# One state in four fed to the scan by ScalarE and transposes, D·x moved to VectorE, and dt sent through DRAM in 16-byte pieces

## The chip, the cores and the metric

The kernel runs on one core of a Trainium2 chip. The metric is device time in microseconds, the median of repeated runs. Inside one core five engines work side by side, each through its own instruction stream: TensorE (PE; PEld is its weight load), VectorE (DVE), ScalarE (ACT), GpSimd (POOL) and SyncE (SP, which here only issues DMAs). They meet through semaphores alone.

## The reference

A Mamba block with its layer norm, a second layer norm over the residual, then an FFN whose inputs and weights are rounded block by block to FP4, and a last layer norm. All in float32; x is 4 x 1024 x 128, so 4 sequences of 1024 tokens; inner width DI = 256, 16 states, 4 conv taps, FFN width 352.

```python
xz = x @ in_proj_w.T + in_proj_b;  x_main, z = split(xz)
xc = silu(causal_conv4(x_main) + conv_b)
ssm = xc @ x_proj_w.T + x_proj_b          # per token: B (16), C (16), dt (1)
delta = softplus(ssm[..., -1:]);  A = -exp(A_log)
def step(h, ts):                          # one token, h is (DI, 16)
    dA  = exp(A[None] * dt[:, :, None])
    dBx = dt[:, :, None] * B_t[:, None, :] * x_t[:, :, None]
    h = dA * h + dBx
    y = einsum('bdn,bn->bd', h, C_t) + D * x_t
y = (y * silu(z)) @ out_proj_w.T + out_proj_b
r = layernorm(x + layernorm(y + x) * ln_gamma + ln_beta)
out = layernorm(r + fp4_linear(silu(fp4_linear(r, w_gate)) * fp4_linear(r, w_up), w_down))
```

## The kernel before, in words

The work is cut into 8 halves of a sequence, 512 tokens each (HALF = 512, made of CH = 4 chunks of 128 tokens). The 256 inner channels are BLKS = 2 blocks of 128 partitions. A *tile* is one state of one half, so there are 16 tiles a half and 128 in all; a tile is numbered j = 16 g + n.

The main loop runs over steps s = 1 to 8, each with 32 slots u = 0 to 31, two slots (the two channel blocks) for each tile. In step s the scan works on half g = s - 1. The same slots carry, written out by hand for each engine, the stages of neighbouring halves: the conv and z projection of half `early` = s + 1, the ssm projection and dt of half f = s, gating, out projection and first norms of half e = s - 2, the FFN of e2 = s - 3 and its output of e3 = s - 4. No planner chooses the order: each engine runs what its `if u == ...` lines say, and waits on semaphores.

Per tile: ScalarE writes dA = exp(A·dt) (`exp_dA`, L692), three tiles ahead and into a ring of five. TensorE writes dBx into PSUM (`place_dbx`, L1349): GpSimd has laid dt·B of each token on the diagonal of a 128x128 matrix (`select_B`, L476, one affine_select for a group of GROUP = 4 states), and x by token times that matrix gives dt·B·x by channel; four matmuls a slot, one a chunk. VectorE runs the recurrence as one tensor_tensor_scan of 512 tokens a slot (`scan`, L991). GpSimd multiplies the states by C (`times_C`, L487), which it finds spread over all partitions by DMA (`load_C`), in a ring of four (hc). TensorE adds the 16 products into y_ps by transposes that accumulate (`sum_states`, L1372), beginning in slot 11. Before that, in slots 9 and 10, `start_y` (L1365) opens y_ps with D·x: 8 matmuls with a diagonal matrix D_diag.

`place_dbx` of slot u waits for the scan of slot u - 2 (it shares the PSUM bank). `sum_states` of tile n waits for hc of tile n; `times_C` of tile j waits until the sum of tile j - 4 has freed the ring. `start_y` waits for the gating of the half before, which still reads y_ps.

Around slots 8 to 16 the projections of half f pass through ScalarE in a chain: `drain_rows` (u = 9, L658), silu of z and of the FFN gate (u = 10, with a table load before and one after), `drain_ssm` (u = 11, L664 to L673, with a table load before its logarithm and one after it for the next exp), `drain_x_tok` (u = 13 and 15, L679). `softplus` on GpSimd (k = 8) then makes dt by token. SyncE writes dt to DRAM in token order, single elements of 4 bytes, and reads it back spread over all partitions (`spread_dt`, L356 and L361); the exps of the next half need it from slot 26 on (`dt_rep`, two buffers). Half 0 gets its dt another way, by a matmul.

SyncE's own order in a step is: last C group of g, store of the output, x for the epilogue, store of C, first C group of f, x for the front, second C group, dt out and in, third C group. A DMA that waits holds back those behind it.

After the loop comes a tail of about 65 us with the gating of the last half (`gate`, L1008), its projections and FFN.

```python
before, odd = (N * (s - 1) + (u - 5) // 2, (u - 5) % 2)
if g is not None and u in (9, 10):
    start_y(g, u - 9)
if g is not None and 11 <= u < 17:
    sum_states(N * g + u - 11, 0); sum_states(N * g + u - 11, 1)
if g is not None and u >= 17:
    sum_states(before, odd)
```

Of the kernel before, what the change touches and what calls it, by code (L numbers as in the profile page):

```python
# [25 lines left out]
def mamba_fp4_ffn_kernel(  # L26
# [45 lines left out]
    SEL_RING = 2  # L72

# [3 lines left out]
    with ExitStack() as ctx:  # L77
# [25 lines left out]
        D_diag = sb("D_diag", [P, BLKS, P])  # L103
# [6 lines left out]
        xc = sb("xc", [P, 2, BLKS, HALF])  # L110
# [4 lines left out]
        dt_rep = sb("dt_rep", [P, 2, HALF])  # L115
# [7 lines left out]
        sel_B = sb("sel_B", [P, SEL_RING, GROUP * CH, P])  # L123
        C_rep = sb("C_rep", [P, N, HALF])
# [79 lines left out]
        C_loaded = [sem(f"C_loaded{q}") for q in range(GROUPS)]  # L204
# [26 lines left out]
        dt_loaded = sem("dt_loaded")  # L231
        dt_diag_ready = sem("dt_diag_ready")
# [6 lines left out]
        sel_ready = sem("sel_ready")  # L239
        dbx_placed = sem("dbx_placed")  # L240
# [42 lines left out]
        SET_XPROJ, SET_Z, SET_DVE = 18, 19, 23  # L283
# [44 lines left out]
        def _(sp):  # L328
# [16 lines left out]
            def load_C(f, q):  # L345
                if q == 0:
                    sp.wait_ge(C_stored, 16 * (f + 1))
                if f > 0:
                    sp.wait_ge(hc_ready, N * (f - 1) + GROUP * (q + 1))
                sp.dma_start(C_rep[:, GROUP * q:GROUP * (q + 1), :].rearrange("p n t -> p (n t)"),  # L350
                             C_dram[f:f + 1, GROUP * q * HALF:GROUP * (q + 1) * HALF].partition_broadcast(P))\
                    .then_inc(C_loaded[q], 16)
# [72 lines left out]
        def _(pool):  # L425
# [42 lines left out]
            def select_B(g, q):  # L468
# [4 lines left out]
                if turn >= SEL_RING:  # L473
                    pool.wait_ge(dbx_placed, 2 * GROUP * (turn - SEL_RING + 1))
                b = Bdt_tok[:, g % 2, GROUP * q:GROUP * (q + 1), :].rearrange("p n c -> p (n c)")
                G.affine_select(out=sel_B[:, turn % SEL_RING, :, :], in_=b.unsqueeze(2).broadcast_to([P, GROUP * CH, P]),  # L476
                                compare_op=ALU.is_equal, fill=0.0, base=0, pattern=[[0, GROUP * CH], [-1, P]],
                                channel_multiplier=1).then_inc(sel_ready, 1)

            def times_C(j):  # L480
                g, n = j // N, j % N
                if n % GROUP == 0:
                    pool.wait_ge(C_loaded[n // GROUP], 16 * (g + 1))
                if j >= HC_RING:
# [4 lines left out]
                                C_rep[:, n:n + 1, :].broadcast_to([P, BLKS, HALF]), ALU.mult).then_inc(hc_ready, 1)  # L489
# [122 lines left out]
        def _(act):  # L612
# [1052 lines left out]
```

## Time and profile before

| what | value |
|---|---|
| runs, median (lowest to highest) | 657.39 us (656.99 to 658.1), 3 runs |
| the profiled execution | 657.68 us, span 656.0 us |
| PE busy | 603.3 us, 92% |
| POOL busy | 488.8 us, 75% |
| DVE busy | 472.2 us, 72% |
| ACT busy | 381.4 us, 58% |
| PE granted clock, mean | 0.977 |

The first scan starts at 30.7 us, the first scans of the following halves at 97.8, 162.6, 233.8, 307.0, 379.9, 453.1 and 522.8 us, and the last scan ends at 591.3 us. In a view of windows each column gives busy us and, in brackets, the number of instructions. In a timeline a row gives start, duration, engine, line, operation, output<-inputs and shape, how many were merged, and in square brackets the idle time ahead of it with what ended it. A float32 matmul leaves two records, a float32 transpose one, so "x8" is four matmuls or eight transposes. A record lasts longer than the spacing to the next one, since TensorE overlaps them; costs are read from the distance of starts.

### The profile page before, as it was taken

The page shows a single profiled execution, that of the slowest core. Times are in us where ns is not written, and L with a number is a line of the kernel's source. Part 1 is how long each engine was busy: PE and PEld are TensorE (multiplying, and loading weights), DVE is VectorE, ACT ScalarE, POOL GpSimd, SP SyncE. Part 2 cuts the span into 40 slices and gives each one's busy share as a digit, 9 for nine tenths or more (in the row PEclk, how much of TensorE's full clock was granted, in tenths as well). Part 3 has the DMA queues.
Part 4 walks back from the last instruction along what each step waited for, and adds up shares of the span by engine and source line. Part 5 has one row for each costly group of instructions (what it writes and reads, how often), then busy time and mean ns, then how long its engine had stood idle before and what let it go on. Part 6 is the DMA issues. An engine that isn't in the chain of part 4 may idle for free.

```text
span 656.0 us, 11013 instructions
## 1 busy us (share of the span) xinstructions
PE 603.3 (92%) x4272; PEld 503.5 (77%) x4272; DVE 472.2 (72%) x705; ACT 381.4 (58%) x645; POOL 488.8 (75%) x362
## 2 busy tenths in 40 slices
PE   6799999999999999999999999999997899889164
PEld 3468887987888887978798888979797789786143
DVE  3499878678569866897669856896669856992833
ACT  2666464846584748747584848656693547234242
POOL 1266878687769975998869975997869977995433
PEclk9899999999999999999999999999999999999597
DMA  3612311222104210332022210321021211000000
GB/s 93 247 43 68 94 68 65 84 83 79 65 19 145 81 65 16 107 105 87 28 80 85 81 65 18 138 90 65 17 83 64 81 65 33 1 1 17 0 16 16
DMA packets 24546, 43.65 MB, mean 67 GB/s; under 512 B 5570, under 2 KB 19374, under 8 KB 20398
## 3 DMA queue, kind: packets, MB, share of 16 engines
q1 hardware_dynamic: 24494, 42.96, 19.5%
q8 instruction: 33, 0.54, 0.4%
q14 instruction: 19, 0.16, 0.1%
HBM read 40.58 MB, written 2.37 MB: 65 GB/s over the span
## 4 chain that ended last, share of the span: by engine, by line
PE 67%; POOL 13%; issue 8%; DVE 7%; DMA 3%; ACT 2%; SPq 0%; POOLq 0%; ACTq 0%; DVEq 0%
PE dbx_ps L1349 25%; PE y_ps L1372 10%; POOL hc L487 6%; PE f_ps L1268 5%; PE gr_ps L1421 4%; PE f_ps L1451 2%; DVE hs L991 2%; PE y_ps L1365 2%; POOL ff_h L531 2%; PE f_ps L1314 2%; DMA dt_dram<-dt_tok 1%; PE f_ps L1303 1%; PE gr_ps L1402 1%; DMA dt_rep<-dt_dram 1%; PE gr_ps L1389 1%
## 5 line engine op out<-in xcount | busy, mean ns | idle before, releaser
L487 POOL TENSOR_TENSOR hc<-hs,C_rep 128x1024 f32<-128x1024 f32 x128 | 303.3, 2372 | 94.9 <-DVE hs L991 56.7
L1349 PEld LDWEIGHTS dbx_ps<-sel_B,x_tok 128*128 128x128 f32 x2048 | 254.9, 192 | 62.8 <-issue 35.6
L1349 PE MATMUL dbx_ps<-sel_B,x_tok 128*128 128x128 f32 x2048 | 275.7, 278 | 11.1 <-DVE hs L991 9.7
L991 DVE TENSOR_TENSOR_SCAN hs<-dA,h_last,dbx_ps 128x512 f32<-128x512 f32 x128 | 162.6, 1273 | 65.5 <-PE dbx_ps L1349 62.4
L991 DVE TENSOR_TENSOR_SCAN hs<-dA,dbx_ps 128x512 f32<-128x512 f32 x128 | 155.2, 1214 | 64.1 <-PE dbx_ps L1349 61.4
L692 ACT ACTIVATE dA<-dt_rep,A_neg 128x512 f32<-128x512 f32 x256 | 172.4, 715 | 48.7 <-DVE hs L991 28.0
L1372 PE MATMUL y_ps<-ident,hc 128*128 128x128 f32 x1024 | 145.8, 273 | 0.2 <-POOL hc L487 0.2
L1372 PEld LDWEIGHTS y_ps<-ident,hc 128*128 128x128 f32 x1024 | 118.6, 141 | 1.3 <-POOL hc L487 0.6
L476 POOL TENSOR_SCALAR_AFFINE_SELECT sel_B<-Bdt_tok 128x2048 f32<-128x2048 f32 x32 | 65.1, 2036 | 0.1
L1268 PE MATMUL f_ps<-xT,conv_wT 128*128 128x512 f32 x112 | 57.9, 603 | 0.0
L732 ACT ACTIVATE ff_q<-gr_ps 128x352 f32<-128x352 f32 x24 | 11.1, 463 | 52.6 <-PE gr_ps L1421 52.6
L1421 PE MATMUL gr_ps<-ffn_wT,x1qT 128*128 128x352 f32 x96 | 32.4, 460 | 0.0
L692 ACT ACT_TABLE_LOAD x22 | 28.2, 1283 | 0.4
L636 ACT ACTIVATE xc<-f_ps,conv_bias 128x512 f32<-128x512 f32 x6 | 4.1, 687 | 31.5 <-PE f_ps L1272 31.5
L499 POOL TENSOR_SCALAR var_eps<-mv 128x4 f32<-128x4 f32 (+1 forms) x25 | 5.8, 234 | 19.7 <-DVE mv L1018 15.4
L1421 PEld LDWEIGHTS gr_ps<-ffn_wT,x1qT 128*128 128x128 f32 x96 | 16.4, 191 | 5.1
L531 POOL TENSOR_TENSOR ff_h<-ff_h,ff_q 128x704 f32<-128x704 f32 x12 | 20.2, 1682 | 0.0
L452 POOL TENSOR_SCALAR sp_low<-sp_exp 128x4 f32<-128x4 f32 x8 | 2.1, 264 | 22.2 <-ACT sp_log L673 21.7
L1268 PEld LDWEIGHTS f_ps<-xT,conv_wT 128*128 128x128 f32 x112 | 17.4, 194 | 1.5 <-issue 1.4
L507 POOL TENSOR_TENSOR rstd<-var_eps,minus_half 128x4 f32<-128x4 f32 (+1 forms) x17 | 17.0, 1003 | 1.4
L1451 PE MATMUL f_ps<-down_wT,ff_n_hqT 128*128 128x128 f32 x144 | 18.0, 275 | 0.0
L713 ACT ACTIVATE x_ring<-y_tok,shift,rstd 128x128 f32<-128x128 f32 x32 | 13.2, 482 | 7.1 <-POOL shift L509 7.0
(239 smaller groups left out, 738.7 us busy)
## 6 DMA issues: line engine op xcount, KB each, us to landing
C_rep<-C_dram SPq DMA_DIRECT2D x32, 1024.0 KB, 4.7
x_front<-in_L_attn_x_dram SPq DMA_DIRECT2D x8, 256.0 KB, 2.8
x_epi<-in_L_attn_x_dram SPq DMA_DIRECT2D x8, 256.0 KB, 2.9
dt_rep<-dt_dram SPq DMA_DIRECT2D x7, 256.0 KB, 4.9
out_dram<-out_sb SPq DMA_DIRECT2D x7, 256.0 KB, 2.3
hs<-in_L_attn_in_proj_w_dram SPq DMA_DIRECT2D x1, 256.0 KB, 2.9
C_dram<-ssm_rows SPq DMA_DIRECT2D x8, 32.0 KB, 2.6
out_dram<-out_sb SPq DMA_DIRECT2D x2, 128.0 KB, 1.8
```

The costliest lines, as they stand in the source:

```text
L476: G.affine_select(out=sel_B[:, turn % SEL_RING, :, :], in_=b.unsqueeze(2).broadcast_to([P, GROUP * CH, P]), compare_op=ALU.is_equal, fill= ...
L487: G.tensor_tensor(hc[:, j % HC_RING, :, :], hs[:, j % H_RING, :].rearrange("p (m t) -> p m t", m=BLKS), C_rep[:, n:n + 1, :].broadcast_to( ...
L507: link(G.tensor_tensor(rstd[:, n, a:z], var_eps[:, n, a:z], minus_half[:, a:z], ALU.pow))
L531: G.tensor_tensor(v, v, ff_q[:, 2 * i:2 * i + 2, :], ALU.mult).then_inc(hidden_ready, 1)
L692: A.activation(dA[:, j % DA_RING, m, :], dt_rep[:, g % 2, :], ACT.Exp, scale=A_neg[:, m, n:n + 1]).then_inc(dA_ready, 1)
L713: last = A.activation(to[:, c * P:(c + 1) * P], r[:, c * P:(c + 1) * P], ACT.Identity, scale=rstd[:, n, c:c + 1], bias=shift[:, n, c:c + 1])
L991: V.tensor_tensor_scan(h, dA[:, j % DA_RING, m, :], dbx_ps[:, m, :], first, ALU.mult, ALU.add)\
L1268: T.matmul(conv_bank(f, m), conv_wT[:, m, tap, :], xT[:, at:at + HALF], start=(tap == 0), stop=False, skip_group_check=True)
L1349: last = T.matmul(dbx_ps[:, m, c * P:(c + 1) * P], x_tok[:, g % 2, c, m * P:(m + 1) * P], sel_B[:, j // GROUP % SEL_RING, n % GROUP * CH + ...
L1372: last = T.matmul(y_slice(c, m), hc[:, j % HC_RING, m, c * P:(c + 1) * P], ident[:, :], is_transpose=True, start=False, stop=(j % N == N - ...
L1421: last = T.matmul(g_ps[:, n, 0:FF], x1qT[:, c * P:(c + 1) * P], ffn_wT[:, n * FF:(n + 1) * FF], start=True, stop=True)
L1451: last = T.matmul(f_ps[:, c * P:(c + 1) * P], hqT[0:w, c, j * P:(j + 1) * P], down_wT[0:w, j, :], start=False, stop=(j == FC - 1), skip_gr ...
```

## The change

- **Three states of four by the diagonal matrices, the fourth another way.** `select_B` writes 12 instead of 16 chunks (SELECTED = 3). For the states 3, 7, 11 and 15 ScalarE multiplies x by token with dt·B (`dbx_by_token`, four activations of 128x256, in the slots u with u % 8 in 1 to 4), and `place_dbx` then transposes the product: four transposes a slot instead of four matmuls.
- **D·x by VectorE.** `start_y` and D_diag go. The first `sum_states` of a half opens the PSUM accumulation and takes over the wait for the gating. VectorE adds D·x in place (`skip_x`, two operations of 128x512 in slot 7), and `gate` moves to slot 8. xc is kept in a ring of three.
- **C in a ring of three groups** instead of four; the DMAs are moved in SyncE's order.
- **dt.** The store to DRAM keeps each partition's four values together (16 bytes); the spread copy lands in dt_raw in that order, and one activation a half (`order_dt`, u = 25) puts it in token order into dt_rep, which has a single buffer.

```diff
+    SELECTED = GROUP - 1
+    C_RING = 3
+    XC_RING = 3
...
-                if f > 0:
-                    sp.wait_ge(hc_ready, N * (f - 1) + GROUP * (q + 1))
...
+                turn = GROUPS * f + q
+                at = GROUP * (turn % C_RING)
+                if turn >= C_RING:
+                    sp.wait_ge(hc_ready, GROUP * (turn - C_RING + 1))
...
+            def store_dt(f):
+
+                sp.wait_ge(dt_chain, 4 * (f + 1))
+                sp.dma_start(dt_dram[f:f + 1, :].rearrange("a (p c) -> p (a c)", p=P), dt_tok[:, :]).then_inc(dt_stored, 16)
 
             def spread_dt(f):
-                sp.wait_ge(dt_chain, 4 * (f + 1))
-                sp.dma_start(dt_dram[f:f + 1, :].rearrange("a (c p) -> p (a c)", p=P), dt_tok[:, :],
-                             allow_slow_non_contiguous=True).then_inc(dt_stored, 16)
                 sp.wait_ge(dt_stored, 16 * f)
                 if f >= 2:
-                    sp.wait_ge(dA_ready, BLKS * N * (f - 1))
-                sp.dma_start(dt_rep[:, f % 2, :], dt_dram[f:f + 1, :].partition_broadcast(P)).then_inc(dt_loaded, 16)
+                    sp.wait_ge(dt_ordered, f - 1)
+                sp.dma_start(dt_raw[:, :], dt_dram[f:f + 1, :].partition_broadcast(P)).then_inc(dt_loaded, 16)
...
-                if g is not None:
-                    load_C(g, GROUPS - 1)
+                if g is not None and g > 0:
+                    load_C(g, 2)
                 if e3 is not None:
                     store(e3)
+                if g is not None:
+                    load_C(g, 3)
+                if f is not None:
+                    store_C(f)
                 if e is not None and e + 1 < HALVES:
                     load_x_epi(e + 1)
-                if f is not None:
-                    store_C(f)
-                    load_C(f, 0)
...
                 if f is not None:
+                    store_dt(f)
+                    load_C(f, 0)
+                    spread_dt(f)
                     load_C(f, 1)
-                    spread_dt(f)
-                    load_C(f, 2)
...
+            def order_dt(f):
+
+                act.wait_ge(dt_loaded, 16 * f)
+                act.wait_ge(dA_ready, BLKS * N * f)
+                A.activation(dt_rep[:, :].rearrange("p (c t) -> p c t", c=CH),
+                             dt_raw[:, :].rearrange("p (t c) -> p c t", c=CH), ACT.Copy).then_inc(dt_ordered, 1)
...
+            def dbx_by_token(g, q, c):
+
+                n = GROUP * q + SELECTED
+                if c == 0:
+                    act.wait_ge(Bdt_ready, g + 1)
+                    if q == 0:
+                        act.wait_ge(x_tok_ready, 2 * (g + 1))
+                    if N * g + n >= GROUP:
+                        act.wait_ge(dbx_placed, 2 * (N * g + n - GROUP + 1))
+                last = A.activation(dbx_tok[:, c, :], x_tok[:, g % 2, c, :], ACT.Copy,
+                                    scale=Bdt_tok[:, g % 2, n, c:c + 1])
+                if c == CH - 1:
+                    last.then_inc(dbx_tok_ready, 1)
...
+                    if g is not None and u % (2 * GROUP) in (1, 2, 3, 4):
+                        dbx_by_token(g, u // (2 * GROUP), u % (2 * GROUP) - 1)
...
+            def skip_x(e, m):
+
+                if m == 0:
+                    dve.wait_ge(y_turned, e + 1)
+                link(V.scalar_tensor_tensor(y_ps[:, m, :], xc[:, e % XC_RING, m, :], columns[:, 6 + m:7 + m], y_ps[:, m, :],
+                                            ALU.mult, ALU.add))
...
+                if n % GROUP == SELECTED:
+                    pe.wait_ge(dbx_tok_ready, j // GROUP + 1)
                 for c in range(CH):
-                    last = T.matmul(dbx_ps[:, m, c * P:(c + 1) * P], x_tok[:, g % 2, c, m * P:(m + 1) * P],
-                                    sel_B[:, j // GROUP % SEL_RING, n % GROUP * CH + c, :], start=True, stop=True)
+                    if n % GROUP == SELECTED:
+                        last = T.transpose(dbx_ps[:, m, c * P:(c + 1) * P], dbx_tok[:, c, m * P:(m + 1) * P], ident[:, :])
+                    else:
+                        last = T.matmul(dbx_ps[:, m, c * P:(c + 1) * P], x_tok[:, g % 2, c, m * P:(m + 1) * P],
+                                        sel_B[:, j // GROUP % SEL_RING, n % GROUP * CH + c, :], start=True, stop=True)
...
-                    if g is not None and u in (9, 10):
-                        start_y(g, u - 9)
```

## Rows read from the trace of the kernel before

**Rows 1.** The page's chain that ended last: shares of the span, by engine.
```profile
PE 67%; POOL 13%; issue 8%; DVE 7%; DMA 3%; ACT 2%; SPq 0%; POOLq 0%; ACTq 0%; DVEq 0%
```
**Rows 2.** Windows: stretch, its length, busy us of PE, PEld, DVE, ACT, POOL, clock.
```profile
307.00:379.90 72.90, 72.90 (x532) 61.74 (x531) 53.86 (x80) 47.79 (x83) 60.31 (x44) 1.00 0.23 74
266.50:294.40 27.90, 27.90 (x203) 23.48 (x202) 27.18 (x47) 14.62 (x24) 26.76 (x24) 1.00 0.32 106
36.90:58.70 21.80, 21.27 (x131) 15.15 (x130) 21.74 (x20) 12.29 (x21) 14.51 (x7) 1.00 0.15 51
497.80:525.50 27.70, 22.36 (x176) 19.59 (x176) 24.70 (x33) 12.95 (x24) 27.13 (x20) 1.00 0.25 81
554.80:591.40 36.60, 31.35 (x255) 28.27 (x253) 36.27 (x57) 11.80 (x20) 35.07 (x24) 1.00 0.02 5
618.30:628.50 10.20, 7.90 (x39) 6.41 (x40) 3.14 (x5) 2.37 (x5) 2.73 (x3) 0.61 0.00 0
```
**Rows 3.** Timeline of PE, slots 9 to 14 of half 3.
```profile
255.63 1.16 PE L1349 MATMUL dbx_ps<-sel_B,x_tok 128*128 128x128 f32 x8
256.62 1.06 PE L1365 MATMUL y_ps<-D_diag,xc 128*128 128x128 f32 x8
257.51 1.06 PE L1349 MATMUL dbx_ps<-sel_B,x_tok 128*128 128x128 f32 x8
...
265.18 0.60 PE L1333 MATMUL f_ps<-ident,xc 128*128 128x128 f32 x4
265.62 1.06 PE L1349 MATMUL dbx_ps<-sel_B,x_tok 128*128 128x128 f32 x8
266.51 1.04 PE L1372 MATMUL y_ps<-ident,hc 128*128 128x128 f32 x8
267.38 1.06 PE L1349 MATMUL dbx_ps<-sel_B,x_tok 128*128 128x128 f32 x8
```
**Rows 4.** Timeline of ACT over the same slots.
```profile
255.73 0.68 ACT L658 ACTIVATE ssm_rows<-f_ps,ssm_bias 33x512 f32<-33x512 f32 x1 [1.02 <-PE f_ps L1314]
...
264.98 1.28 ACT L692 ACT_TABLE_LOAD   x1
266.27 1.34 ACT L692 ACTIVATE dA<-dt_rep,A_neg 128x512 f32<-128x512 f32 x2
```
**Rows 5.** Groups by line and form: shapes, count, busy us, mean ns, idle before.
```profile
L692 ACT ACTIVATE dA<-dt_rep,A_neg 128x512 f32<-128x512 f32 x256 | 172.4, 715 | 48.7 <-DVE hs L991 28.0 <-DMA dt_rep<-dt_dram 17.7 <-DVE dt_rep L935 2.7
L713 ACT ACTIVATE x_ring<-y_tok,shift,rstd 128x128 f32<-128x128 f32 x32 | 13.2, 482 | 7.1 <-POOL shift L509 7.0
L1061 DVE SCALAR_TENSOR_TENSOR y_tok<-gr_ps,y_tok 128x512 f32<-128x512 f32 x8 | 5.3, 668 | 0.0
L476 POOL TENSOR_SCALAR_AFFINE_SELECT sel_B<-Bdt_tok 128x2048 f32<-128x2048 f32 x32 | 65.1, 2036 | 0.1
```
**Rows 6.** Timelines of POOL, SyncE, ACT and PE in half 3.
```profile
263.12 2.36 POOL L487 TENSOR_TENSOR hc<-hs,C_rep 128x1024 f32<-128x1024 f32 x1 [5.50 <-PE y_ps L1372]
278.99 0.36 SPq L356 DMA_DIRECT2D dt_dram<-dt_tok  x1
288.53 0.33 SPq L361 DMA_DIRECT2D dt_rep<-dt_dram  x1
293.73 0.72 ACT L692 ACTIVATE dA<-dt_rep,A_neg 128x512 f32<-128x512 f32 x1 [2.78 <-DMA dt_rep<-dt_dram]
296.51 1.13 PE L1303 MATMUL f_ps<-xT,z_wT 128*128 128x512 f32 x2 [0.28 <-ACT xc L640]
```
**Rows 7.** The page's DMA issues: KB each, median us to landing.
```profile
C_dram<-ssm_rows SPq DMA_DIRECT2D x8, 32.0 KB, 2.6
```
**Rows 8.** Timelines of DVE in the tail and of POOL at the start.
```profile
603.08 1.29 DVE L1008 TENSOR_TENSOR gate_z<-y_ps,gate_z 128x512 f32<-128x512 f32 x2 [6.59 <-PE y_ps L1380]
606.86 0.89 DVE L1163 TENSOR_REDUCE hs<-ff_h 128x44 f32<-128x704 f32 x1 [1.70 <-POOL ff_h L578]
26.68 2.01 POOL L476 TENSOR_SCALAR_AFFINE_SELECT sel_B<-Bdt_tok 128x2048 f32<-128x2048 f32 x1
```

More of the change, by code:

```diff
@@ L114, in mamba_fp4_ffn_kernel @@
         x_tok = sb("x_tok", [P, 2, CH, DI])
-        dt_rep = sb("dt_rep", [P, 2, HALF])
+        dt_raw = sb("dt_raw", [P, HALF])
+        dt_rep = sb("dt_rep", [P, HALF])
         Bdt_tok = sb("Bdt_tok", [P, 2, N, CH])
@@ L203, in mamba_fp4_ffn_kernel @@
         C_stored = sem("C_stored")
-        C_loaded = [sem(f"C_loaded{q}") for q in range(GROUPS)]
+        C_loaded = [sem(f"C_loaded{q}") for q in range(C_RING)]
         stored = sem("stored")
@@ L630, in silu_conv_at_once @@
                     act.wait_ge(conv_filled, BLKS * f + m + 1)
-                    A.activation(xc[:, f % 2, m, :], r_ps if m else f_ps[:, :], ACT.Silu, bias=conv_bias[:, m:m + 1])\
+                    A.activation(xc[:, f % XC_RING, m, :], r_ps if m else f_ps[:, :], ACT.Silu, bias=conv_bias[:, m:m + 1])\
                         .then_inc(xc_ready, 1)
@@ L688, in exp_dA @@
                     elif n == 0:
[L689 removed]
+                        act.wait_ge(dt_ordered, g)
                     if j >= DA_RING:
                         act.wait_ge(scanned, 2 * (j - DA_RING + 1))
[L692 removed]
+                A.activation(dA[:, j % DA_RING, m, :], dt_rep[:, :], ACT.Exp,
                              scale=A_neg[:, m, n:n + 1]).then_inc(dA_ready, 1)
+            def dbx_by_token(g, q, c):
[10 more added lines that the diff above has]
+                    last.then_inc(dbx_tok_ready, 1)
             def drain_y(e, b):
@@ L807, in _ @@
                         normalise_x1(e)
+                    if f is not None and u == 25:
+                        order_dt(f)
                     if early is not None and u == 26:
@@ L916, in _ @@
             put(V.tensor_copy(gamma_beta[:, :, :], y_ps[:, 0, 256:512].rearrange("p (k n) -> p k n", k=2)))
-            for n in range(BLKS):
-                put(V.tensor_scalar(D_diag[:, n, :], ident[:, :], columns[:, 6 + n:7 + n], None, ALU.mult))
             assert done[0] == SET_DVE, done
@@ L934, in _ @@
             dve.wait_ge(dt_filled, 1)
-            V.tensor_copy(dt_rep[:, 0, :], y_ps[:, 1, :]).then_inc(dt_spread, 1)
+            V.tensor_copy(dt_rep[:, :], y_ps[:, 1, :]).then_inc(dt_spread, 1)
             def ffw_link(ins):
@@ L1124, in _ @@
                     if e is not None and u == 7:
+                        skip_x(e, 0)
+                        skip_x(e, 1)
+                    if e is not None and u == 8:
                         gate(e, 0)
@@ L1200, in _ @@
             token_moments(2)
+            skip_x(LAST, 0)
+            skip_x(LAST, 1)
             gate(LAST, 0)
@@ L1313, in ssm_by_channel @@
                 for m in range(BLKS):
-                    last = T.matmul(to, xproj_T[:, m, :], xc[:, f % 2, m, :], start=(m == 0),
+                    last = T.matmul(to, xproj_T[:, m, :], xc[:, f % XC_RING, m, :], start=(m == 0),
                                     stop=(m == BLKS - 1))
@@ L1354, in y_slice @@
                 return y_ps[:, c // 2, (c % 2) * DI + m * P:(c % 2) * DI + (m + 1) * P]
-            def start_y(g, b):
-                if g > 0:
-                    pe.wait_ge(gated, BLKS * (g - 1) + b + 1)
-                else:
-                    pe.wait_ge(dt_spread, 1)
-                    pe.wait_ge(set_dve, SET_DVE)
-                for c in (2 * b, 2 * b + 1):
-                    for m in range(BLKS):
-                        T.matmul(y_slice(c, m), xc[:, g % 2, m, c * P:(c + 1) * P], D_diag[:, m, :],
-                                 start=(c == 2 * b and m == 0), stop=False, skip_group_check=True)
-            def sum_states(j, b):
+            def sum_states(j, b):
+                g, n = j // N, j % N
+                if n == 0:
+                    if g > 0:
+                        pe.wait_ge(gated, BLKS * g)
+                    else:
+                        pe.wait_ge(dt_spread, 1)
+                        pe.wait_ge(set_dve, SET_DVE)
                 pe.wait_ge(hc_ready, j + 1)
@@ L1372, in sum_states @@
                         last = T.matmul(y_slice(c, m), hc[:, j % HC_RING, m, c * P:(c + 1) * P], ident[:, :],
-                                        is_transpose=True, start=False, stop=(j % N == N - 1), skip_group_check=True)
+                                        is_transpose=True, start=(n == 0 and c == 2 * b and m == 0),
+                                        stop=(n == N - 1), skip_group_check=True)
                 last.then_inc(y_added, 1)
```

46 lines of the change are left out of this document (24 added, 22 removed).

## The prediction

> **What bounds the kernel now.** I read four views in this order. The chain of waits puts 67% of the span on TensorE and 13% on GpSimd [rows 1]. The windows, taken half by half, then show how near that is to a wall: in half 4, which stands for halves 3 to 5, TensorE is busy 72.90 of 72.90 us, GpSimd 60.31, VectorE 53.86, ScalarE 47.79 [rows 2]. So an instruction taken off TensorE shortens a half, unless another engine is at its wall just there. The same view cut finer shows where that is so: from 266.5 to 294.4 (slots 13 to 26) VectorE is busy 27.18 of 27.90 us and GpSimd 26.76; in the first half VectorE fills 21.74 of 21.80 us between 36.9 and 58.7; at the end of half 6 GpSimd fills 27.13 of 27.70 us; and in the last half VectorE fills 36.27 of 36.60 us from slot 13 on [rows 2]. Last I read the timelines of TensorE and ScalarE against each other in slots 8 to 14, because that is where ScalarE has its longest unbroken run: the rows of ssm are drained at 255.73, and silu, three more table loads and the drain of ssm follow without a gap until the exps of slots 12 and 13 start at 266.27 [rows 4]. TensorE's slot 14 starts at 267.38 [rows 3], only 0.5 us after the exp of slot 12 ends (266.27 + 0.62 = 266.9). Today nothing in slot 14 needs that exp's neighbourhood. After the change it does.
>
> **TensorE, part by part.** Four matmuls of `place_dbx` or of `start_y` take 0.89 us (256.62 to 257.51), four transposes 0.44 us (265.18 to 265.62) [rows 3]. The fourth states are 8 slots a half, so 8 x 0.45 = 3.6 us go; `start_y` takes 2 x 0.89 = 1.8 us with it. That is 5.4 us of 73 a half and 43 us for the kernel, if TensorE alone decided. The opening of y_ps by `sum_states` in slot 11 costs nothing new: the same transposes run with another flag. They now wait for both gatings, where `start_y` waited in slot 9; the gating is priced below.
>
> **ScalarE's four activations.** They are 128x256 with one scale column. The trace has none such. Near rows: an exp of 512 elements with one column lasts 715 ns, and two take 1.34 us, so they follow each other every 0.62 us and overlap by 0.09 [rows 4, 5]; 128 elements with two columns last 482 ns, 0.39 net of the overlap [rows 5]. Bounds 0.39 and 0.62; a third of the way is 0.47, and the shorter row carries a column more, so I take 0.45. Sixteen a half are 7.2 us on an engine with 25 us free, so in sum they are hidden. By place they are not. The ones for slot 14 stand in slots 9 to 12. That of slot 9 runs in the 1.02 us that ScalarE waits for the ssm rows [rows 4]; those of slots 10, 11 and 12 stretch the unbroken run by 3 x 0.45 = 1.35. The groups for slots 6, 22 and 30 lie where ScalarE waits for others; I cost them at nothing, and if that cover failed for one of them it would cost up to 4 x 0.45 = 1.8 a half.
>
> The Trainium skill (ScalarE: Activation LUTs, What ACT_TABLE_LOAD costs) gives 280 ns plus 0.833 ns an element for one pointer operand, and 93 ns of overlap back to back: 0.40 us for 256 elements. By that rule the 715 ns exp should be 707, so the trace agrees; the sum would be 0.15 us a half better, 1 us in all.
>
> **So slot 14 waits.** From one slot 14 to the next slot 8 TensorE gains 3.6 us (all eight slots of transposes lie in that stretch), plus the 0.28 us it waits for xc at 296.51 [rows 6], 3.9 together. From the ssm rows to slot 14 it used to take 267.38 - 255.73 = 11.65 us. Now ScalarE's run ends at 11.2 + 1.35 = 12.5 after the rows, with 0.1 for the semaphore 12.6: 1.0 us lost. TensorE, 1.8 us quicker there without `start_y`, stands at slot 14 for about 2.8 us, with sums, x by token and all later dBx queued behind it. The period of a half falls by 3.9 - 1.0 = 2.9 us, not 5.4.
>
> Does slot 13 to 26 let 1.8 us (slots 14, 15, 22, 23) through? VectorE has 0.7 us free there [rows 2], and its scan of slot 14 can start some 0.5 us earlier relative to TensorE, because transposes end sooner. Further, TensorE runs ahead of the scans by one slot before it blocks. I take off 0.4 us for near misses (bounds 0 and 1.1 = 1.8 - 0.7): 2.5 us a half.
>
> **GpSimd** has 5.50 us of waiting for a free hc buffer at slot 11 [rows 6], which moves ahead with TensorE, and its select falls from 16 to 12 chunks: 2.04 x 1/4 = 0.5 us, four times a half [rows 5]. It stays ahead of TensorE. **VectorE** gains two operations like L1061, 0.67 us each [rows 5], 1.3 us together, in slot 7, with gate one slot later; VectorE waits between scans there, and TensorE needs the gated z only in slot 11. Nothing for the six middle halves; were the cover gone, 1.3.
>
> **SyncE and dt.** The store of 4-byte elements is issued at 278.99 and the spread copy can go only at 288.53, 9.5 us later; ScalarE then waits 2.78 us for it [rows 6]. Stores of small size land in 2.6 us [rows 7], which I take for 16-byte pieces (bounds: 2.6 and 9.5). dt then lands near 287, even if the C group issued just ahead of it is served first. `order_dt` adds 0.6 us (as a 512-element activation, bounds 0.6 and 1.3 for its strided input) in slot 25, within the 2.78 us that went. The stall was hidden already but for 0.28 us, so that is all dt brings. Moved in SyncE's queue: the first C group of f now stands behind dt's store (279 in place of 267.6, needed at slot 0 of the next half, 25 us later); the third waits for the last product of the half before, with the output store and the fourth group queued behind it, all needed over 20 us later. No cost.
>
> **The ends.** Start: the first select ends when the first dBx starts, so 0.5 us [rows 5, 8]. First half up to slot 14: VectorE is full [rows 2], I take 0.6 of `start_y`'s 1.8 (bounds 0 and 1.8). Six periods from there: 6 x 2.5 = 15.0. End of half 6, where GpSimd is full: two selects of 0.5 and an earlier start of 0.7 give 1.7. Last half: there is no ssm run on ScalarE, so slots 6, 7 and `start_y` count, 2.7 less 0.3 for the gating: 2.4; after slot 13 VectorE is full and nothing more comes. Tail: `skip_x` puts 1.3 us ahead of gate at 603.08, but VectorE waits 1.70 us for GpSimd at 606.86 [rows 8]; I take a loss of 0.2 (bounds 0 and 1.3). Sum: 0.5 + 0.6 + 15.0 + 1.7 + 2.4 - 0.2 = 20.0. The profiled execution took 657.68 us, 0.3 above the median of 657.39; 657.7 - 20.0 = 637.7, and as a median 637.4. I say 637.5.
>
> **Rivals.**
> 1. *No stall at slot 14: TensorE's saving comes through whole.* For it: TensorE is the wall nearly everywhere. Against it: ScalarE's gapless run. It gives 5.7 less 0.4 = 5.3 a half: 657.4 - 6 x 5.3 - 5.0 = 620.6.
> 2. *VectorE is the wall in slots 13 to 26 besides the stall.* For it: 27.18 of 27.90 us. Against it: work it does after slot 13 can begin earlier. 1.8 us shrink to 0.7, and a near miss at GpSimd's last products costs as much as before: 1.4 a half, 657.4 - 6 x 1.4 - 5.0 = 644.0.
> 3. *The dt part does not do what it says*: 16-byte pieces take as long as 4-byte ones, the order copy comes on top of the wait, and the xc of the next half comes late: 0.28 back and 0.6 to 1 more. 657.4 - 20 + 6 x 1.0 = 643.4.
> 4. *TensorE's clock falls in each half, and the kernel gets slower.* The granted clock is 1.00 throughout a half and 0.61 in the tail after TensorE stood still [rows 2], between the levels 2.4 and 1.2 GHz. The place would be behind the 2.8 us stand at slot 14. At 1.2 GHz each us of TensorE work takes two; at 2.9 us of such work a half the gain is gone. With 6 us: 657.4 - 20 + 6 x 6 = 673. Against it: TensorE is nearly full before and after the stand, and the clock is 1.00 over a half in which `sum_states` already makes 128 transposes [rows 2].
>
> **How the numbers follow.** The forecast 0.62, rival 1 0.10, rival 2 0.15, rival 3 0.06, rival 4 0.03, and 0.04 for a loss of a kind I don't see. The forecast's own range is 633 to 642: the activation's bounds give -1.1 and +3, the near misses -2.4 and +4. For 8 in 10 the range takes in rivals 2 and 3 and reaches toward 1: 627 to 647. Faster by over 0.2% (1.3 us, about what a measurement here can tell) 0.93, within it 0.03, slower 0.04.
>
> **What would show it.** Right: TensorE waits 2 to 3 us ahead of the dBx of slot 14 in halves 1 to 6 and not in the last; four-transpose slots take 0.44 us; the new activations are spaced 0.4 to 0.5 us; first scans of the middle halves 70 to 71 us apart; GpSimd's 5.5 us wait as before or a little shorter; no wait of an exp for dt; clock 1.00. Wrong: halves 68 us apart (rival 1) or 71.5 and more with VectorE or GpSimd as releaser; a wait for dt_raw; a granted clock under 1.

## The result, and the profile after

| what | before | after |
|---|---|---|
| runs, median (lowest to highest) | 657.75 us (656.99 to 659.66), 4 runs | 642.58 us (640.82 to 643.96), 4 runs |
| the profiled execution | 657.68 us, span 656.0 | 641.83 us, span 640.1 |

The ratio is 0.9766, 95% interval 0.974 to 0.9792: faster by 2.3%, about 15 us. The forecast was 637.5 us with a range of 627 to 647. The time lies inside the range, but two terms of the sum were badly wrong, and a rival given 0.03 did happen, in part. Other terms made up for some of it, and part of that was luck, as the account below says.

The page of the changed kernel: busy times, the granted clock and the chain.
```profile
PE 569.0 (89%) x3888; PEld 464.5 (73%) x3888; DVE 478.9 (75%) x719; ACT 437.9 (68%) x780; POOL 474.5 (74%) x362
...
PEclk9899999999999999899989999899989999999697
...
PE 64%; ACT 12%; DVE 10%; POOL 6%; issue 6%; DMA 1%; SPq 0%; DVEq 0%; POOLq 0%; ACTq 0%
```
TensorE is busy for 34 us less (603.3 before), but only 16 us came of it. ScalarE's share of the chain went from 2% [rows 1] to 12%: it is a link of the chain now, where before it hardly was one. And the clock's row has digits of 8 in the middle, where half 4 ran at 1.00 before [rows 2].

Here is how that looks at slot 14 of half 3, in the timeline of TensorE (the kernel after; beside [rows 3]). A "stand" is a stretch in which TensorE has nothing it may start.
```profile
253.94 1.06 PE L1403 MATMUL dbx_ps<-sel_B,x_tok 128*128 128x128 f32 x8
254.84 1.04 PE L1422 MATMUL y_ps<-ident,hc 128*128 128x128 f32 x8
258.07 0.63 PE L1401 MATMUL dbx_ps<-ident,dbx_tok 128*128 128x128 f32 x4 [2.19 <-ACT dbx_tok L725]
258.53 1.63 PE L1422 MATMUL y_ps<-ident,hc 128*128 128x128 f32 x8
259.95 1.06 PE L1382 MATMUL f_ps<-ident,xc 128*128 128x128 f32 x4
260.81 1.06 PE L1401 MATMUL dbx_ps<-ident,dbx_tok 128*128 128x128 f32 x4
261.66 1.32 PE L1422 MATMUL y_ps<-ident,hc 128*128 128x128 f32 x8
```
TensorE stands for 2.19 us, and ScalarE's product is what ends it. Then four transposes take 0.86 us (259.95 to 260.81) where they take 0.44 at full clock. The windows of the granted clock just there (same columns as [rows 2]): behind the stand of half 2, then behind that of half 3.
```profile
189.50:194.00 4.50, 4.50 (x44) 4.50 (x42) 4.50 (x12) 4.05 (x9) 4.42 (x4) 1.00 0.19 56
258.10:262.80 4.70, 4.70 (x28) 4.70 (x29) 3.15 (x7) 3.35 (x6) 4.53 (x4) 0.64 0.01 3
```
After the stands of halves 3, 4, 5 and 6 the clock ran at its lower level of 1.2 GHz for 3.4 us; after those of halves 1 (1.44 us) and 2 (2.20 us) it stayed at 2.4 GHz.

ScalarE's side of it, and dt, in ScalarE's timeline and its group of products (after; [rows 4 to 6]).
```profile
245.48 0.68 ACT L672 ACTIVATE ssm_rows<-f_ps,ssm_bias 33x512 f32<-33x512 f32 x1 [0.69 <-PE f_ps L1363]
...
257.43 0.49 ACT L725 ACTIVATE dbx_tok<-x_tok,Bdt_tok 128x256 f32<-128x256 f32 x1
...
281.08 1.15 ACT L701 ACTIVATE dt_rep<-dt_raw 128x512 f32<-128x512 f32 x1
282.27 0.72 ACT L713 ACTIVATE dA<-dt_rep,A_neg 128x512 f32<-128x512 f32 x1
...
L725 ACT ACTIVATE dbx_tok<-x_tok,Bdt_tok 128x256 f32<-128x256 f32 x128 | 63.4, 497 | 0.0
```
The first row is the drain of the ssm rows. The last product of the group ends at 257.92 (257.43 + 0.49) and TensorE goes on 0.15 us later. `order_dt` starts without a wait for dt, and the exp behind it has no idle time, where it waited 2.78 us [rows 6]. The other prices seen in the trace: a select takes 1.58 us in place of 2.04, and GpSimd's wait of 5.50 us [rows 6] has become 4.42.

The first scans of the halves are at 30.7, 93.1, 155.9, 224.5, 296.1, 367.8, 439.5 and 508.4 us. Below, "the lead" is how much earlier a scan starts than in the kernel before, each counted from its own first scan. At slot 16 of the halves 0 to 7 the lead of the changed kernel is 2.9, 5.4, 7.1, 8.7, 10.0, 11.5, 13.0 and 14.9 us, and 14.9 at the last scan. The tail adds 1.0, together the 15.9 us between the spans.

Two of these figures hang on where the clock's slow stretches fell in the execution that was profiled. Around the first scan the clock is at 1.2 GHz for 3.4 us, from 29.0 us in the kernel before and from 26.7 in the changed one, and a lead of 1.0 us is there at slot 1 of half 0. In the third profiled execution of the changed kernel that stretch begins at 29.0 too: the lead at slot 1 is -0.2, and 1.7 at slot 16. The tail of that execution, whose first slow stretch is 17.1 us long as in the kernel before (13.7 in the first execution), takes 67.3 us, 1.4 more than before.

### The profile page after: what moved, and what is told of

Same layout as the page of the kernel before. It is cut to its first block, busy times and chain, and to the rows that moved or that the text cites. A ratio compares the mean times of both kernels' runs of the same rounds, so it can differ in the third digit from the quotient of the medians.

```text
span 640.1 us, 10511 instructions
## 1 busy us (share of the span) xinstructions
PE 569.0 (89%) x3888; PEld 464.5 (73%) x3888; DVE 478.9 (75%) x719; ACT 437.9 (68%) x780; POOL 474.5 (74%) x362
## 4 chain that ended last, share of the span: by engine, by line
PE 64%; ACT 12%; DVE 10%; POOL 6%; issue 6%; DMA 1%; SPq 0%; DVEq 0%; POOLq 0%; ACTq 0%
PE dbx_ps L1403 19%; PE y_ps L1422 12%; PE f_ps L1317 8%; PE gr_ps L1472 4%; DVE hs L1028 4%; PE dbx_ps L1401 4%; POOL hc L501 3%; PE f_ps L1502 3%; ACT L713 2%; ACT dA L713 2%; PE f_ps L1363 2%; ACT L687 1%; PE gr_ps L1440 1%; PE f_ps L1352 1%; ACT L666 1%
## 5 line engine op out<-in xcount | busy, mean ns | idle before, releaser
L1403 PEld LDWEIGHTS dbx_ps<-sel_B,x_tok 128*128 128x128 f32 x1536 | 190.9, 192 | 57.4 <-issue 28.8
L1403 PE MATMUL dbx_ps<-sel_B,x_tok 128*128 128x128 f32 x1536 | 208.3, 279 | 14.0 <-DVE hs L1028 13.4
L713 ACT ACTIVATE dA<-dt_rep,A_neg 128x512 f32<-128x512 f32 x256 | 177.1, 716 | 17.6 <-DVE hs L1028 13.6
L1422 PE MATMUL y_ps<-ident,hc 128*128 128x128 f32 x1024 | 149.3, 277 | 0.1
L1422 PEld LDWEIGHTS y_ps<-ident,hc 128*128 128x128 f32 x1024 | 121.9, 144 | 1.2 <-issue 0.7
L725 ACT ACTIVATE dbx_tok<-x_tok,Bdt_tok 128x256 f32<-128x256 f32 x128 | 63.4, 497 | 0.0
L1401 PE MATMUL dbx_ps<-ident,dbx_tok 128*128 128x128 f32 x256 | 40.6, 283 | 15.3 <-ACT dbx_tok L725 12.4
L1401 PEld LDWEIGHTS dbx_ps<-ident,dbx_tok 128*128 128x128 f32 x256 | 31.7, 146 | 28.7 <-issue 20.9
L488 POOL TENSOR_SCALAR_AFFINE_SELECT sel_B<-Bdt_tok 128x1536 f32<-128x1536 f32 x32 | 50.6, 1582 | 0.1
L513 POOL TENSOR_SCALAR var_eps<-mv 128x4 f32<-128x4 f32 (+1 forms) x25 | 5.9, 235 | 19.7 <-DVE mv L1062 15.9
L1472 PEld LDWEIGHTS gr_ps<-ffn_wT,x1qT 128*128 128x128 f32 x96 | 16.4, 191 | 5.1
```

Of the source, the lines that this page charges most:

```text
L713: A.activation(dA[:, j % DA_RING, m, :], dt_rep[:, :], ACT.Exp, scale=A_neg[:, m, n:n + 1]).then_inc(dA_ready, 1)
L725: last = A.activation(dbx_tok[:, c, :], x_tok[:, g % 2, c, :], ACT.Copy, scale=Bdt_tok[:, g % 2, n, c:c + 1])
L1401: last = T.transpose(dbx_ps[:, m, c * P:(c + 1) * P], dbx_tok[:, c, m * P:(m + 1) * P], ident[:, :])
L1403: last = T.matmul(dbx_ps[:, m, c * P:(c + 1) * P], x_tok[:, g % 2, c, m * P:(m + 1) * P], sel_B[:, j // GROUP % SEL_RING, n % GROUP * CH + ...
L1422: last = T.matmul(y_slice(c, m), hc[:, j % HC_RING, m, c * P:(c + 1) * P], ident[:, :], is_transpose=True, start=(n == 0 and c == 2 * b an ...
L1472: last = T.matmul(g_ps[:, n, 0:FF], x1qT[:, c * P:(c + 1) * P], ffn_wT[:, n * FF:(n + 1) * FF], start=True, stop=True)
```

## The experiments

Ratios are against the kernel before on the same chip, whose median was 657.69 us in the first group of runs, 659.65 in the second (another chip: old dt, D·x on VectorE alone, the fourth states alone, D·x on TensorE in two halves) and 658.82 in the third. The changed kernel was not run on the second group's chip, so comparisons across groups go by the ratio. Measured us are medians. Interval of 95% in brackets.

### The changed kernel again


> The changed kernel as it is, run beside the three edits of it so that they have a partner on the same chip. Every theory: 641 to 644 us, TensorE standing 1.4 to 2.2 us ahead of slot 14 in halves 1 to 6, and the granted clock at half for about 3.4 us behind that stand in some of the halves 2 to 6.

Measured: 641.7 us, ratio 0.9759 [0.9738, 0.978]. The clock fell after the same four stands. In a third set of runs, sent later:

> The changed kernel once more, beside these two: 641 to 643 us, ratio 0.974 to 0.979, the same under every theory. It ties the second group of runs, whose chip ran the kernel before some 2 us slower, to the first.

Measured: 642.08 us, ratio 0.9747 [0.9722, 0.9771]. In its profiled execution the clock fell in five halves, 2 to 6 (0.63 in the window from 189.5 to 194).

### The ScalarE group for slot 14 four slots earlier
```diff
-                    if g is not None and u % (2 * GROUP) in (1, 2, 3, 4):
-                        dbx_by_token(g, u // (2 * GROUP), u % (2 * GROUP) - 1)
+    # first slots of the four groups: 1, 5, 17, 25 (were 1, 9, 17, 25)
+                    if g is not None and u in DBX_SLOTS:
+                        dbx_by_token(g, *DBX_SLOTS[u])
-        dbx_tok = sb("dbx_tok", [P, CH, DI])
+        dbx_tok = sb("dbx_tok", [P, 2, CH, DI])
```


> The four ScalarE activations for the transposes of slots 14 and 15 move from slots 9 to 12 (inside ScalarE's unbroken run) to slots 5 to 8, with two buffers for the product. Nothing is left out. Theory A (the stand at slot 14 and the clock fall behind it hold the half): no stand at slot 14, clock 1.00 through the loop, 2 to 3 us less in each of the halves 1 to 6, so 626 to 632 us. Rival B (VectorE's wall in slots 13 to 26 would take the time anyway, the stand only hides it): at most 0.7 us a half comes through, 638 us or more.

Measured: **628.34 us**, ratio 0.9553 [0.9532, 0.9574], as theory A asked; rival B fell. Slots 13 to 15 of half 3 in its timeline of TensorE:
```profile
253.24 0.60 PE L1402 MATMUL dbx_ps<-ident,dbx_tok 128*128 128x128 f32 x4
253.68 1.04 PE L1423 MATMUL y_ps<-ident,hc 128*128 128x128 f32 x8
255.53 0.66 PE L1383 MATMUL f_ps<-ident,xc 128*128 128x128 f32 x4 [0.82 <-ACT x_tok L694]
256.03 0.60 PE L1402 MATMUL dbx_ps<-ident,dbx_tok 128*128 128x128 f32 x4
```
No wait for the product is left, only 0.82 us for a drain, and from the first scan to the last the clock is 1.00. The lead at the last scan is 29.1 us (14.9 in the changed kernel). So the stand, with what it does to the clock, costs the changed kernel 13 to 14 us (13.4 by the medians, 14.2 by the lead), nearly as much as the whole change gained. This is the fastest version of the study.

### TensorE kept busy during the stand
```diff
+                if n == GROUP + SELECTED and m == 0 and 0 < g < HALVES - 1:
+                    for c in range(2 * CH):
+                        T.matmul(dbx_ps[:, m, c % CH * P:(c % CH + 1) * P], x_tok[:, g % 2, c % CH, 0:P], ident[:, :],
+                                 start=True, stop=True)
                 if n % GROUP == SELECTED:
                     pe.wait_ge(dbx_tok_ready, j // GROUP + 1)
```


> The changed kernel with eight extra matmuls (1.8 us) ahead of the wait of slot 14, in halves 1 to 6: they write the PSUM bank that the transposes overwrite, so the result stays. Theory A (the clock falls because TensorE stands): the transposes of slot 14 still start when the activation is done, but the clock stays at 1.00 in the loop and the 1.2 us lost between the scans of slots 14 and 16 in halves 3 to 6 come back: 5 us less than the changed kernel, 637 to 639. Rival C (TensorE is slow there for another cause, such as ScalarE's and VectorE's traffic on PSUM): the slow stretch stays, 642 to 645.

Measured: 636.98 us, ratio 0.9689 [0.9673, 0.9706]; rival C fell. The same slots, and the clock of the window behind them, where it was 0.64:
```profile
254.83 1.95 PE L1399 MATMUL dbx_ps<-ident,x_tok 128*128 128x128 f32 x16
257.09 0.66 PE L1405 MATMUL dbx_ps<-ident,dbx_tok 128*128 128x128 f32 x4 [0.32 <-ACT dbx_tok L725]
...
258.10:262.80 4.70, 4.70 (x45) 4.70 (x44) 4.70 (x12) 4.31 (x9) 4.53 (x5) 1.00 0.13 38
```
Eight matmuls whose results are overwritten make the kernel 5 us faster. ScalarE's product comes no earlier for them (the lead at slot 14 of half 3 is 9.9 us with and without them); what they save is the clock. Between slot 16 of half 2 and of half 6 the lead grows by 11.9 us, against 5.9 in the changed kernel: 6.0 us for four falls, 1.5 each. What is left between this kernel and the one with the early group, 8.6 us, I put down to the stand itself.

### D·x left out
```diff
-                        skip_x(e, 0)
-                        skip_x(e, 1)
+                        pass
```
(and the same in the tail; the output lacks D·x).

> The changed kernel with D times x left out altogether (it is in no product and no sum), so that VectorE loses the two operations of slot 7 and of the tail. Theory D (in the last half VectorE is full from slot 9 on, and there the two operations cost their whole 1.3 us or more): the last half ends 1.3 to 2.3 us earlier, the middle halves stay within 0.3 us each, 640 to 641.5. Rival E (VectorE hides them everywhere, and the last half's gain is lost at the end of half 6 to GpSimd): no change in the last half, 642 to 643.

Measured: 641.62 us, ratio 0.9757 [0.9739, 0.9775]. In the middle halves the two operations cost nothing (lead at slot 16 of half 6: 13.2, against 13.0 and 13.2 in the first two profiled executions of the changed kernel). In the last half they cost 1.3 to 1.5 us (16.4 against 14.9 and 15.0 at slot 16). In the profiled execution the tail gave the gain back: its first stretch at 1.2 GHz lasted 17.1 us in place of 13.7.

### dt in single elements again
```diff
-                sp.dma_start(dt_dram[f:f + 1, :].rearrange("a (p c) -> p (a c)", p=P), dt_tok[:, :]).then_inc(dt_stored, 16)
+                sp.dma_start(dt_dram[f:f + 1, :].rearrange("a (c p) -> p (a c)", p=P), dt_tok[:, :],
+                             allow_slow_non_contiguous=True).then_inc(dt_stored, 16)
...
-                    if f is not None and u == 25:
-                        order_dt(f)
```


> The changed kernel, but with dt sent as before: stored in single elements of 4 bytes, spread straight into dt_rep with two buffers, no order copy. Theory F (cover hides either way): the store takes about 9.5 us again and dt lands near 283 in half 3, where the exp of slot 26 begins at 282.3, and ScalarE saves the 1.15 us of order_dt; neither is on the path: 641 to 643.5 us, the same as the changed kernel. Rival G (since the wait for dt is on ScalarE, and silu of xc and z stand behind it, the old way costs the 0.28 us of TensorE a half and more): 644 us and over, with a wait for dt_rep ahead of the exp over 2 us.

Measured: 652.52 us, ratio 0.9899 [0.9879, 0.9918]; my theory F fell and rival G held. Timelines of SyncE, ScalarE and TensorE in half 3:
```profile
273.99 0.37 SPq L364 DMA_DIRECT2D dt_dram<-dt_tok  x1
283.73 0.33 SPq L371 DMA_DIRECT2D dt_rep<-dt_dram  x1
...
290.00 0.72 ACT L710 ACTIVATE dA<-dt_rep,A_neg 128x512 f32<-128x512 f32 x1 [3.24 <-DMA dt_rep<-dt_dram]
...
293.17 1.13 PE L1347 MATMUL f_ps<-xT,z_wT 128*128 128x512 f32 x2 [1.27 <-ACT xc L654]
```
The store takes 9.7 us again. In the kernel before, the same wait of 2.78 us cost TensorE 0.28 us [rows 6]; now 3.24 us cost it 1.27. I take the reason to be that the slots in between have become shorter for TensorE, since four of them carry transposes, while the store takes as long as ever; no run tests that by itself. From slot 27 to slot 31 this kernel falls back behind the changed one by 2.0, 0.7, 2.1, 1.6, 2.2 and 0.6 us in halves 0 to 5.

This run also says something on the clock. In halves 3 and 4 it stayed at 1.00 behind the stands, and in half 2 it fell. Its stand in half 4, and a window that begins inside the stand and ends 2.2 us behind it:
```profile
336.81 0.63 PE L1396 MATMUL dbx_ps<-ident,dbx_tok 128*128 128x128 f32 x4 [2.20 <-ACT dbx_tok L722]
...
335.00:339.00 4.00, 2.19 (x20) 2.22 (x21) 2.28 (x11) 3.99 (x8) 4.00 (x3) 1.00 0.00 0
```
The stand is as long as the one of 2.19 us that was followed by a fall.

### D·x on VectorE alone, the fourth states alone, dt alone
Three kernels take the change apart. The first keeps all four states of a group on the diagonal matrices; the second keeps D·x on TensorE; the third does both, so that only dt and the rings are changed.
```diff
-    SELECTED = GROUP - 1
+    SELECTED = GROUP
...
-                        skip_x(e, 0)
-                        skip_x(e, 1)
...
+                    if g is not None and u in (9, 10):
+                        start_y(g, u - 9)
```


> The changed kernel with all four states of a group fed by the diagonal matrices as before: no activations by token, no transposes for dBx; D x by VectorE, rings of three and dt stay as changed. Theory A (the stand at slot 14 is made by the ScalarE group): no stand at slot 14, clock 1.00 in the loop, and TensorE keeps the 1.8 us of start_y and the 0.28 of dt in each half: 657.7 less 7 x 2 is 643 to 645 us. Rival H (the 1.8 us of start_y are taken up by other walls, VectorE or GpSimd in slots 13 to 26, even without the stand): 648 us and more.

Measured: 652.87 us, ratio 0.9895 [0.9865, 0.9925]. There is no stand at slot 14. Scaled to the first group's 657.69 it is 650.8, 6 us beyond theory A and what rival H asked for. In halves 2 to 6 the lead grows by 1.7 us from slot 8 to slot 11 and falls by 0.4 to 0.7 at slot 15, where VectorE's full stretch begins. The clock stayed up in all these halves, but not in the last one. TensorE's timeline there, and the window around it:
```profile
542.22 2.08 PE L1401 MATMUL dbx_ps<-sel_B,x_tok 128*128 128x128 f32 x8 [1.21 <-DVE hs L1026]
...
541.00:546.00 5.00, 3.79 (x21) 3.78 (x21) 3.62 (x3) 4.66 (x6) 0.77 (x1) 0.66 0.50 210
```
With a stand of 1.21 us for a scan the clock fell for 3.4 us. In this half the lead falls by 2.1 us (7.3 at slot 8, 5.2 at slot 16). In the changed kernel, with the same `skip_x` and the same stand but no fall, it falls by 0.6 over these slots (15.5 to 14.9); so 1.5 us are the clock's. The profiled execution was the slowest of the four (654.50 us).

> The changed kernel with D x back on TensorE by start_y in slots 9 and 10 (skip_x left out, gate waits as before); the fourth states by ScalarE and transposes, the rings and dt as changed. Theory A: slot 14 is set by ScalarE, so start_y's 1.8 us only fill the stand (2.2 to about 0.4 us), the clock stays 1.00 and the half is as long as in the variant with filler matmuls: 636 to 639 us, faster than the whole change. Rival I (each us of TensorE counts): 641.7 plus 7 x 1.8 is 650 us and more.

Measured: 639.61 us, ratio 0.9697 [0.9682, 0.9712], so about 4 us faster than the whole change; scaled to the first group it is 637.8, as theory A asked. The stand of half 3 has become 0.78 us:
```profile
261.59 0.63 PE L1399 MATMUL dbx_ps<-ident,dbx_tok 128*128 128x128 f32 x4 [0.78 <-ACT dbx_tok L726]
```
and behind none of the stands did the clock fall (once it did in the loop, in slot 4 of half 1, for 1.2 us of the lead, with no stand over 0.9 us ahead of it).

> The kernel before with the dt part and the rings alone: all four states by the diagonal matrices, D x by start_y. Theory M (what dt was priced at from the trace of before: TensorE's wait of 0.28 us for xc in each of six halves goes, and nothing else): 1.7 us, ratio 0.9965 to 0.9985. Rival N (dt is worth here what it is worth in the changed kernel, 1 us a half): 7 us and more, ratio under 0.99.

Measured: 657.99 us, ratio 0.9989 [0.9978, 1.0], which is just outside theory M's figures and cannot be told from nothing; rival N fell. The lead at the last scan is 1.3 us, near the 1.7 of the prediction.

### The early group, with D·x on TensorE in two halves and in all
```diff
+                    if g is not None and g >= LAST - 1 and u in (9, 10):
+                        start_y(g, u - 9)
```
(without `g >= LAST - 1` in the second kernel).

> The variant with the second ScalarE group in slots 5 to 8 and dbx_tok in two buffers, and besides D x of the last two halves by start_y on TensorE as before, which takes skip_x out of the last half's slot 7 and out of the tail. Theory D (VectorE is the wall in the last half, 1.4 us came when D x was left out there): TensorE's 1.8 us a half cost something in steps 7 and 8, VectorE's 1.4 us and up to 1.3 us in the tail come back: 626 to 629 us. Rival J (TensorE's 1.8 us count in both halves): 630 us and more.

Measured: 630.55 us, ratio 0.9559 [0.9538, 0.958], no different from 0.9553 (scaled to 657.69 it is 628.7, within D's figures and under J's). `start_y` costs 1.6 us in half 6 and 0.9 in the last, and 1.3 come back at its slot 8, the first behind the gating. There is nothing to gain.

> The variant with the second ScalarE group in slots 5 to 8, and D x in every half by start_y on TensorE. With the group early there is no stand at slot 14 that start_y could fill. Theory K (once the stand is gone, D x on VectorE pays by what it paid where no state goes by ScalarE, 1.0 us a half over slots 11 to 16, less the 1 to 2 us it costs in the last half): 7 x 1.0 less 2, 5 us over the variant with the group early, ratio 0.961 to 0.965. Rival L (D x on VectorE is worth nothing anywhere, as the stretch with it and without it came out alike when D x was left out): within 1.5 us of that variant, ratio 0.954 to 0.958.

Measured: 637.46 us, ratio 0.9679 [0.9658, 0.9699]. Both theories missed: with the stand gone, D·x on VectorE is worth 0.0126 of the time, 8.3 us, or 1.5 us in each middle half. Some 1.2 of the 8.3 are again a fall of the clock in slot 4 of half 1, which only this kernel and the one with the fourth states alone show.

### What the parts are worth
The period of the middle halves (first scans of halves 3 and 6, a third of the distance), and the ratio:

| states by ScalarE | D·x on | dt | period | ratio |
|---|---|---|---|---|
| none | TensorE | before | 73.1 | 1 |
| none | TensorE | new | 72.6 | 0.9989 |
| none | VectorE | new | 71.7 | 0.9895 |
| fourth, slots 9 to 12 | TensorE | new | 70.2 | 0.9697 |
| fourth, slots 9 to 12 | VectorE | new (the change) | 71.7 | 0.9759 |
| the same, TensorE kept busy | VectorE | new | 70.0 | 0.9689 |
| fourth, slots 5 to 8 | TensorE | new | 70.1 | 0.9679 |
| fourth, slots 5 to 8 | VectorE | new | 68.7 | 0.9553 |

D·x on VectorE gains 0.9 us a half where no state goes by ScalarE, loses 1.5 in the changed kernel, and gains 1.5 with the group early. The loss is the clock: in the change, D·x on VectorE only makes TensorE stand 2.2 us in place of 0.8, and after the longer stand the clock falls. The rows with 70.2 and 70.0 bear that out: in both, ScalarE sets the start of slot 14 and the clock stays up, and whether D·x is on TensorE or on VectorE changes the half by only 0.2 us.

## Why the prediction was right or wrong

**The stand at slot 14: right in place and cause, 0.6 us too long.** The wait stands where it was forecast, with ScalarE as releaser, in halves 1 to 6 and not in the last; it is 2.19 us in place of 2.8. ScalarE's side came out as forecast: from the ssm rows to slot 14 it takes 12.6 us (245.48 to 258.07). So it is TensorE that came to slot 14 later than I had it, 10.4 us behind the rows and not 9.9; why is not shown. The products follow each other every 0.40 us, not every 0.45. Here the estimate from the Trainium skill (ScalarE: Activation LUTs, What ACT_TABLE_LOAD costs), 0.40, was the better one. Moving the group four slots forward removed the wait, so its cause is shown. Four transposes take 0.44 us, as read.

**The six periods, 15.0: mis-sized, 10.1 measured** (lead at slot 16: 2.9 in half 0, 13.0 in half 6). Without the falls of the clock the size was near: with TensorE kept busy the same stretch gives 18.9 - 2.9 = 16.0. Its halves 3 to 6 give 3.0 each (11.9 in four), which is the 2.9 of the forecast without the 0.4 that I took off for near misses. What failed is the step of rival 4. I gave it 0.03 because TensorE was nearly full before and after the stand and the clock was 1.00 over a half full of transposes; "clock 1.00" stood in the list of what would be right. The trace of before held no stand of this kind inside a half (the longest of the loop are 1.30 and 1.74 us, at the starts of half 2 and of the last half), so a full half was no evidence on it. The size that I gave the rival, 6 us a half, was far off too: it is 1.5 us, in four or five halves of six. First scans of the middle halves are 71.7 us apart, not 70 to 71.

**The last half, 2.4: mis-sized, 0.5 measured** (lead 14.4 at its slot 0, 14.9 at its end). The view of VectorE from slot 13 on was right, but the wall now starts earlier. VectorE in the last half before, then after:
```profile
542.80 1.28 DVE L991 TENSOR_TENSOR_SCAN hs<-dA,h_last,dbx_ps 128x512 f32<-128x512 f32 x1 [1.64 <-PE dbx_ps L1349]
544.00 1.26 DVE L1008 TENSOR_TENSOR gate_z<-y_ps,gate_z 128x512 f32<-128x512 f32 x2
```
```profile
527.23 1.28 DVE L1028 TENSOR_TENSOR_SCAN hs<-dA,h_last,dbx_ps 128x512 f32<-128x512 f32 x1 [1.19 <-PE dbx_ps L1401]
528.42 1.39 DVE L1044 SCALAR_TENSOR_TENSOR y_ps<-xc,columns,y_ps 128x512 f32<-128x512 f32 x2
529.72 1.27 DVE L1028 TENSOR_TENSOR_SCAN hs<-dA,h_last,dbx_ps 128x512 f32<-128x512 f32 x1
530.91 1.26 DVE L1052 TENSOR_TENSOR gate_z<-y_ps,gate_z 128x512 f32<-128x512 f32 x2
532.09 3.87 DVE L1028 TENSOR_TENSOR_SCAN hs<-dA,h_last,dbx_ps 128x512 f32<-128x512 f32 x3
```
`skip_x` and `gate` stand between scans with no idle time left around them. I had costed `skip_x` at nothing in slot 7 for the middle halves, rightly, but did not charge it in the last, where it is 1.3 to 1.5 us by the kernel without D·x. In that kernel the lead grows by 1.8 us over the last half (14.6 to 16.4). With the fourth states alone, where `start_y` stays, it grows by 1.0, nearly all of it in slots 6 and 7, which carry transposes. So the `start_y` that I counted with 1.8 us brings under 1: it comes too late for a full VectorE.

**D·x as a gain: the sign was not asked.** The prediction took `start_y`'s 1.8 us and the stand together, and never asked what the change would do without that part. It would be 4 us faster.

**dt, 0.28 a half: right for the kernel before, wrong as what the part is worth.** Alone it brings 0.8 us by the medians, which is within the noise, and 1.3 by the scans. In the changed kernel its removal costs 0.9899 - 0.9759 = 0.014, 9 us. That hurt nothing in the sum, which asked for the difference with both in place, but anyone who had dropped the part as too small would have lost over half of the change. In half 3 its store took 1.4 us until the spread copy could go (268.29 to 269.72), not 2.6, and `order_dt` 1.15 us for its strided input, near its upper bound of 1.3 and not the 0.6 that I took; dt landed early enough for both to be hidden.

**The small terms.** Start and first half, 0.5 + 0.6: the first scan starts at 30.7 us as before (at 32.0 and 30.2 in the other two profiled executions, so half a microsecond cannot be told there), and the lead at slot 16 of half 0 is 2.9. Of that, 1.0 is there at slot 1 and is the clock's, as the third profiled execution shows (1.7 at slot 16). The other 1.9 come from slot 5 on: the fourth state's shorter slots already count in the first half, and I had given VectorE's full stretch too much weight. End of half 6, 1.7: 1.4 from slot 16 to the next half. Tail, -0.2: +1.0. The half-clock stretch at its start was 13.7 us long against 17.1, though `skip_x` did take its 1.4 us there; where the stretch was 17.1 us long, the tail lost 1.4. In sum 2.9 + 10.1 + 1.4 + 0.5 + 1.0 = 15.9, against 20.0: the clock behind the stands took 6 and the last half 2, while the first half, the tail and the near misses that did not come gave 4 back. Of these 4, 1.2 of the first half and 1.2 of the tail are luck: they hang on where slow stretches of the clock fell, and the third execution did not have them. That the time lies in the range owes something to this.

**Rivals 1 and 2.** With the group early, rival 1's case (no stand) came about, and rival 2's wall can be read in it. In half 3 the lead grows by 0.9 us up to slot 9 (slots 6 and 7 by transposes), by 1.5 up to slot 11 (`start_y`), by 0.8 up to slot 26 where the transposes of slots 14, 15, 22 and 23 offer 1.8, and by 1.1 up to the next half (slots 30 and 31, and dt): 4.3 in place of my 5.3. VectorE lets through about the 0.7 us that it had free [rows 2]. So rival 2 was right on the wall where nothing stands at slot 14. With the stand in place the wall took nothing: rival 2's 1.4 a half compares with the 3.0 of the kernel whose TensorE is kept busy. Its time, 644.0, is nearer to the measured 642.6 than the forecast's 637.5, but by luck, for the time lost is the clock's.

## What to carry to other kernels

Where a change lets an engine stand that was full until now, ask first whether the work can be issued earlier in the other engine's stream: here a move by four slots was worth nearly as much as the whole change. Price each part of a change with the other parts in place; D·x was worth +6 (give or take 2), -4 and +8 us, and dt 1 and 9, by what stood beside them. And taking work off an engine that another change has already made wait can cost time. Last, a forecast that adds up stretches of one trace should say how much of each hangs on where the clock was slow in that execution.

## What the runs showed of the hardware

TensorE's granted clock fell to 1.2 GHz for 3.4 us after a stand of 2.19 us between full stretches. It did so in four, four and five of six halves in the three profiled executions of the changed kernel, and in three, others among them, with the old dt. Stands of 2.19 and 2.20 us are in the rows with a fall behind them and without; what decides between them was not settled, and neither was why the stand of 1.44 us in half 1 was never followed by one. A long stand is not needed either: a fall of 3.4 us came with one of 1.21 us in the last half of one kernel, and in slot 4 of half 1 of two kernels with no stand over 0.9 us ahead of it. Each fall behind a stand of 2.19 us cost 1.5 us, and eight useless matmuls in the stand kept the clock at 2.4 GHz in all six halves.

A store of 512 values in pieces of 4 bytes held the copy that reads it back for 9.5 to 11.6 us over the halves; in pieces of 16 bytes it was 1.4 us in most halves and at most 3.5. A copy by ScalarE of 128x512 float32 with its input read at a stride of 16 bytes took 1.15 us, where an exp of as many elements takes 0.72.
